# Two more experts' weights through casting DMAs, affine rows one step later, and a new order of the first products

**Profiler page.** One profiled execution on the slowest core, in us unless ns is written; L12 is line 12 of the kernel. 1 busy time (PEld: TensorE's weight loads), 2 busy tenths in 40 slices (PEclk: granted clock), 3 DMA queues, 4 the chain that ended last, 5 costly groups with the idle time before them and its releaser, 6 DMA issues.

```text
span 125.7 us, 2768 instructions
## 1 busy us (share of the span) xinstructions
PE 118.6 (94%) x902; PEld 109.5 (87%) x902; DVE 96.5 (77%) x411; ACT 83.3 (66%) x208; POOL 69.0 (55%) x71
## 2 busy tenths in 40 slices
PE   6995997999899999999999999999999999999990
PEld 3643665889899999999999999999999999999990
DVE  0358899999998999999889899997867239523481
ACT  4288997997898795494957954958446454555500
POOL 2279966998649735640695256407953444444400
PEclk9999999999999999999999999999999999999999
DMA  2999999876991000020000000200000002000002
GB/s 62 220 371 411 407 377 182 141 141 81 198 202 27 3 0 0 0 89 3 3 0 0 5 0 3 83 3 5 0 0 0 5 0 83 0 8 0 0 0 83
DMA packets 3380, 10.05 MB, mean 80 GB/s; under 512 B 396, under 2 KB 868, under 8 KB 3364
## 3 DMA queue, kind: packets, MB, share of 16 engines
q0 software_dynamic: 1296, 4.72, 17.6%
q1 hardware_dynamic: 2068, 5.14, 12.0%
HBM read 8.81 MB, written 1.05 MB: 78 GB/s over the span
## 4 chain that ended last, share of the span: by engine, by line
PE 73%; DVE 18%; issue 2%; POOL 2%; ACT 2%; DVEq 0%; POOLq 0%
PE p_y L485 32%; PE p_h L463 30%; DVE left L895 3%; DVE acc L1080 2%; PE p_y L362 2%; DVE top L903 2%; DVE left L908 1%; DVE above L863 1%; PE p_g L411 1%; PE p_a L387 1%; POOL w_lo L687 1%; PE p_s L346 1%; PE p_x L399 1%; ACT act_waste L556 1%; PE p_s L439 1%
## 5 line engine op out<-in xcount | busy, mean ns | idle before, releaser
L708 POOL TENSOR_TENSOR h_lo<-h_act,h_hi 128x512 fp32r<-128x512 f32 x31 | 40.9, 1321 | 41.5 <-ACT h_hi L596 38.2
L588 ACT ACTIVATE h_act<-p_h,small_sb 128x256 f32<-128x256 f32 x64 | 26.7, 468 | 21.3 <-PE p_h L463 21.1
L463 PE MATMUL p_h<-xt_hi,w_hi 128*128 128x256 f32 x128 | 33.1, 281 | 0.1
L1080 DVE SCALAR_TENSOR_TENSOR acc<-p_y,comb,acc 128x256 f32<-128x256 f32 x55 | 24.0, 475 | 11.6 <-PE p_y L485 10.9
L463 PE MATMUL p_h<-xt_hi,w_lo 128*128 128x256 f32 x128 | 32.9, 279 | 0.0
L485 PE MATMUL p_y<-w_hi,h_hi 128*128 128x256 f32 x126 | 26.0, 287 | 0.4 <-DVE acc L1080 0.4
L463 PE MATMUL p_h<-xt_lo,w_hi 128*128 128x256 f32 x128 | 25.5, 280 | 0.0
L485 PE MATMUL p_y<-w_hi,h_lo 128*128 128x256 f32 x126 | 25.2, 281 | 0.0
L485 PE MATMUL p_y<-w_lo,h_hi 128*128 128x256 f32 x126 | 25.1, 281 | 0.0
L463 PEld LDWEIGHTS p_h<-xt_hi,w_hi 128*128 128x128 f32 x128 | 24.1, 188 | 0.4 <-issue 0.4
L463 PEld LDWEIGHTS p_h<-xt_hi,w_lo 128*128 128x128 f32 x128 | 24.1, 189 | 0.0
(11 more groups left out here) (144 smaller groups left out, 185.0 us busy)
## 6 DMA issues: line engine op xcount, KB each, us to landing
w_lo<-w POOLq DMA_DIRECT2D x6, 512.0 KB, 6.1
w_sb<-w SPq DMA_DIRECT2D x5, 512.0 KB, 7.3
w_hi<-w POOLq DMA_DIRECT2D x3, 512.0 KB, 8.3
x_sb<-x SPq DMA_DIRECT2D x1, 768.0 KB, 10.0
out<-acc SPq DMA_DIRECT2D x3, 256.0 KB, 2.5
x_sb<-x SPq DMA_DIRECT2D x1, 256.0 KB, 3.7
out<-acc SPq DMA_DIRECT2D x2, 128.0 KB, 2.0
attn_sb<-attn SPq DMA_DIRECT2D x1, 192.0 KB, 4.5
```

The costliest lines, as they stand in the source:

```text
L463: last = nc.tensor.matmul(dst, w_[:, e, 0, k, c * P:(c + 1) * P], v[:, b % 2, k, :], start=n == 0, stop=n == len(trio) - 1)
L588: last = nc.scalar.activation(h_act[:, s % 2, c], tiled(p_h[s % 2])[:, c, :], ACT.Gelu, bias=b1_sb[:, e, c:c + 1])
L708: nc.gpsimd.tensor_tensor(h_lo[:, s % (LAG + 1)], h_act[:, s % 2], h_hi[:, s % (LAG + 1)], ALU.subtract).then_inc(h_lo_ready, 1)
L1080: last = nc.vector.scalar_tensor_tensor(acc[:, b % 2, t], tiled(y_bank(s, t))[:, t, :], comb[:, b, t, 0, e:e + 1], so_far, ALU.mult, ALU.add)
```

**Timings so far.**

- median of 3 runs: 127.34 us
- profiled execution, its own time: 127.56 us
- span of its trace: 125.7 us
- PE (TensorE matmul) busy: 118.6 us, 94%
- DVE (VectorE) busy: 96.5 us, 77%
- ACT (ScalarE) busy: 83.3 us, 66%
- POOL (GpSimd) busy: 69.0 us, 55%
- granted TensorE clock: 1.00 in every slice
- chain that ended last: PE 73%, DVE 18%, POOL 2%, ACT 2%, issue 2%
- casting DMA `w_hi<-w`, issue to landing: 8.3 us (median of 3)
- accumulating DMA `w_lo<-w`, issue to landing: 6.1 us (median of 6)

**Computes.**

```python
x = x + attn(ctx_512, layernorm(x))      # sim, its top 76 of 256, sigmoid, symmetrised, blended with layernorm(x)
n = layernorm(x)
probs = softmax(n @ gate_w); score, idx = top_k(probs, 2); score /= sum(score)
combine = einsum('tk,tke->te', score, one_hot(idx, 8)) * alpha
h = gelu(einsum('th,ehi->eti', n, fc1_w) + fc1_b)         # 8 experts, 256 x 256
y = einsum('eti,eih->eth', h, fc2_w) + fc2_b
x = x + einsum('eth,te->th', y, combine)
```

**Change tried.** Experts 6 and 7 move from GpSimd's casts to casting DMAs, whose starts stand behind `weight_rest(2)` and `weight_rest(3)`. ScalarE's `base(b + 1)` moves from step 2 of a batch to step 3. At step 0 all 8 products with `xt_hi` come before the 4 with `xt_lo`; the other steps keep their order.

```diff
--- before.py
+++ after.py
@@ -27,8 +27,8 @@
 REPLACED = -3.0e38
 ROUNDS = 2
 DAMPINGS = (0.8, 0.5)
-POOL_HI = (0, 1, 2, 6, 7)
-CAST_IN = (3, 4, 5)
+POOL_HI = (0, 1, 2)
+CAST_IN = (3, 4, 5, 6, 7)
 WARM_FIRST = 9
 WARM_BEFORE_XN = 14
 B2_AFTER = 4
@@ -452,16 +452,18 @@
                     pe.wait_ge(h_act_ready, s - 1)
                 else:
                     pe.wait_ge(sim_copied, sim_count(BATCHES - 1, TILES - 1))
-                trio = [(w_, xt_hi, k) for k in range(CH) for w_ in (w_hi, w_lo)]
-                trio += [(w_hi, xt_lo, k) for k in range(CH)]
-                for c in range(CH):
-                    dst = tiled(p_h[s % 2])[:, c, :]
-                    for n, (w_, v, k) in enumerate(trio):
-                        if e == 0 and c == 0 and w_ is w_hi:
-
-                            pe.wait_ge(xt_hi_ready if v is xt_hi else xt_lo_ready, b * CH + k + 1)
-                        last = nc.tensor.matmul(dst, w_[:, e, 0, k, c * P:(c + 1) * P], v[:, b % 2, k, :],
-                                                start=n == 0, stop=n == len(trio) - 1)
+                high = [(c, w_, xt_hi, k) for c in range(CH) for k in range(CH) for w_ in (w_hi, w_lo)]
+                low = [(c, w_hi, xt_lo, k) for c in range(CH) for k in range(CH)]
+                if s:
+                    products = [p for c in range(CH) for p in high + low if p[0] == c]
+                else:
+                    products = high + low
+                for n, (c, w_, v, k) in enumerate(products):
+                    if e == 0 and c == 0 and w_ is w_hi:
+
+                        pe.wait_ge(xt_hi_ready if v is xt_hi else xt_lo_ready, b * CH + k + 1)
+                    last = nc.tensor.matmul(tiled(p_h[s % 2])[:, c, :], w_[:, e, 0, k, c * P:(c + 1) * P],
+                                            v[:, b % 2, k, :], start=n == 0, stop=n == len(products) - 1)
                 last.then_inc(h_ready, 1)
 
             def down(s):
@@ -654,6 +656,7 @@
                     nc.scalar.activation(b2_hi[:], b2_sb[:], ACT.Copy).then_inc(b2_hi_ready, 1)
                 if e == 2 and more:
                     sigmoid(b + 1)
+                if e == 3 and more:
                     base(b + 1)
                 if e == 5:
                     comb_hi_of(b)
@@ -728,15 +731,15 @@
                 gate_lo_ready, 1)
             weight_lo(1, 0)
             weight_rest(2)
+            weight_cast_in(6)
             pool.wait_ge(base_sum, 1)
             weight_lo(0, 1)
             weight_rest(3)
+            weight_cast_in(7)
             rstd(veps2, rstd2, 0, ln2_veps, ln2_rstd)
             pool.wait_ge(xn_ready, TILES)
-            weight_hi(6)
             weight_rest(4)
             weight_lo(1, 1)
-            weight_hi(7)
             rstd(veps1, rstd1, 1, ln1_veps, ln1_rstd)
             for s in range(STEPS):
                 b, e = divmod(s, EXPERTS)
```

**Effect.** Run time stayed within half a per cent, down by 0.34%.

With the change the kernel takes 127.06 us (median of 7 runs, 127.02 to 127.40) against 127.52 us (127.17 to 127.60) beside it: ratio 0.9966, 95% interval 0.9952 to 0.9980, so 0.46 us less. The profiled execution took 127.03 us, with a span of 125.2 us.

The account below looks back on a forecast made before the run. TensorE was taken to set the pace from about 22.6 us, after a serial chain of the first batch's normalisation. The terms 0.35 - 0.15 - 0.55 = -0.35 us took 127.34 to 127.0 us, range 126.4 to 127.6.

Parts of the forecast that it names:

- The gap at step 4: TensorE's wait before step 2's down products for VectorE's first accumulation closes, since GpSimd's two weight casts go away: -0.55 us.
- "beside" GpSimd's work: VectorE was late because its two left operations took 1.28 and 1.94 us beside GpSimd's cast and its successors.
- The first products later: Expert 7's DMA start ahead of the second layernorm's power delays the power, xn, its transposes and the first product: +0.35 us.
- Expert 6's start: The start of expert 6's casting DMA falls in idle time of GpSimd and costs nothing.
- High products first: In step 0, eight high products hide the wait of the products that first read xt_lo: -0.15 us.
- The affine rows: ScalarE's rows one step later let step 3's gelu start earlier, but TensorE does not wait for it: nothing.
- The way to a slower time: Expert 6's transfer lands late for ScalarE's copy at 26.1 us, the gap stays, expert 7's start costs 0.7: 127.9 us; slower 0.12.

**Why the prediction was right, and which of its steps were off.**

**The main cause of the gain** is that two casts of 128x1024 left GpSimd at 22 to 26 us. They had made two operations of VectorE (those that write `left`, 128x256 each, in the threshold search of the next batch; "left operations" below) last 1.28 and 1.94 us instead of 0.42, which put its first accumulation at 33.51 us and left TensorE idle for 0.42 us ahead of the down products of step 2. With the change the accumulation starts at 32.10 us and the gap is gone, which is worth 0.66 us by the second pair of these products. With the casting DMAs alone the gap also went (median 127.17 against 127.56 us). With both casts put back on GpSimd, into buffers that nobody reads and with the weights still on their new path, the operations took 1.27 and 1.94 us, the gap was 0.57 us and the kernel took 127.98 us, against 127.53 for the kernel before beside it. The profile names no other wait of TensorE in the loop, before or after, so most of the shift stays to the end (last pair of products 122.28, then 121.74 us).

**The gap at step 4, forecast -0.55 us: right in the mechanism, 0.11 us too small.** VectorE was to come about 1.5 us earlier, and came 1.41 us earlier. The first pair of down products followed the pair ahead of it after 0.23 us instead of 0.82, which is 0.59 us and what the rhythm of the products had promised (0.58), against the 0.42 us of idle time that the profile notes. The second pair gave 0.07 us more, since before the change it came 0.31 us after the first, and now 0.24.

**Both casts needed: the prediction's reason was too loose.** It said that the operations were slow "beside" GpSimd's work. With one spare cast of the same size put into the changed kernel, which ended at 25.70 us, nothing was stretched but the first operation by 0.12 us, and the kernel took 127.16 us. What counts is alignment: a left operation that begins inside one of GpSimd's large passes (a cast of 128x1024, a low part of 128x512) ends 0.28 to 0.30 us after that pass, and the first one's delay pushes the second into the next pass. In the kernel before the first ended at 26.24 us, 0.30 after the cast; the second began at 26.41 us instead of 25.8, inside the low part of step 0 (26.27 to 28.05 us), and ended at 28.35. The Trainium skill states the rule in "SBUF — State Buffer", section "SBUF: two separate sides": VectorE operations with two SBUF inputs and GpSimd operations that read SBUF contend for one pair of ports, and the one that starts first holds it for the whole instruction. By that rule, the trace agrees where the pass is large, and the kernel before holds the control: for the first batch the same left operation reads one of its two inputs from PSUM, began inside a cast of 128x1024 and took 0.42 us all the same. It ended at 12.60 us, 0.02 after the cast and not 0.3.

```profile
11.55 1.03 POOL L676 CAST w_hi<-w_sb 128x1024 fp32r<-128x1024 f32 x1
12.18 0.42 DVE L895 SCALAR_TENSOR_TENSOR left<-above,p_s 128x256 f32<-128x256 f32 x1
```

The accumulation, one of whose inputs is in PSUM, took 0.85 us for two beside a low part (32.10 us) and without one (33.51 us). Where the pass is small the trace does not agree, and the measurement decides: left operations with both inputs in SBUF that began inside the record of the power of 128x2 took 0.41 us (26.17 us with one spare cast, 50.86 us in the kernel before).

**The first products later, forecast +0.35 us: mis-sized.** The start of expert 7's casting DMA ahead of the second layernorm's power delayed the first product by 0.20 us (22.64 to 22.84). The prediction took 0.60 us for this start, from 19.85 us on, and added some time between it and the power, 0.35 us in all. The 0.60 us held (0.57 behind the start ahead of it, 19.78 to 20.35 us), but the records overlap and nothing was added between them: GpSimd was free again 0.15 us after 20.20, when the power had begun before, and the power ended 0.19 us later. With the power put ahead of that start, xn (the second layernorm's result) started 0.24 us earlier but the kernel took 127.04 us, no clear gain: in its trace the clock of TensorE rose to its upper level only at 22.10 us, the transposes ahead of that started 0.20 to 0.24 us apart instead of 0.11 to 0.15, and the first product came at 22.85 us all the same. That this start delays xn is shown; that it costs time is not. Expert 6's start, forecast to cost nothing, cost nothing: it lay at 16.34 to 17.25 us, where GpSimd had stood idle, and VectorE's statistics behind it started at 18.92 us (18.95 before).

**High products first, forecast -0.15 us: right in the sum, wrong as a term of its own.** Step 0 took 1.47 us instead of 1.62. But with the new order alone the kernel took 127.55 us against 127.56: the gap at step 4 was still there, 0.46 us, since VectorE and not TensorE set its end. The gain counts only once the gap is closed: from the first product of the loop to the last pair the changed kernel took 98.90 us, and 99.00 with the casting DMAs alone, so 0.10 of the 0.15 us is seen there. The prediction named it as a term by itself and did not say that it depends on the gap's closing.

**The affine rows, forecast nothing: right.** With ScalarE's affine rows put back in step 2 the kernel took 127.08 us, with them in step 3 127.06.

**The way to a slower time did not happen in the traces.** The prediction feared that expert 6's transfer would land too late for ScalarE's negated copy. It landed at 23.56 us, and the copy started at 26.28, directly behind the work ahead of it. Expert 7's was the closer one: landed at 27.63 us, copied at 28.69. Four single runs took 128.5 to 128.7 us, all in three of the kernels with the new transfers (4 of 32 runs); there was none in the 31 runs of the changed kernel, the one with both spare casts and the one with the affine rows put back, and none in 33 runs of the kernel before. No trace was taken of such a run. A later transfer can come near: with the power put first, the accumulating DMA of expert 5 landed at 35.22 us and its first product started at 35.43, while in the changed kernel it landed at 33.35 us, 2.06 ahead of the product. Whether a late transfer is behind the four is open.

**The size.** +0.20, -0.15 and -0.66 us by the rows make -0.61; -0.54 us is left at the end of the traces, the medians moved by -0.46 us, and the forecast was -0.35 to 127.0 us. Two sizes were off, both to the cautious side: the late start was put 0.15 us too high, the gap 0.11 us too low. That 127.0 still met the measured 127.06 us comes from the starting point: the kernel before took 127.52 us beside the changed one, and 127.34 in the three runs that the prediction started from. That part is luck.

**What to carry to other kernels.**

Where VectorE is late at a gap of the bottleneck engine, look for its operations whose time varies with nothing but the moment, and for a GpSimd pass that spans their start; moving the pass to a DMA can pay though GpSimd itself has time to spare. A gap also hides every gain ahead of it, so close it first and then judge the small ones. Check a named releaser against the code when two engines end within 0.1 us of each other.

**What the runs showed of the hardware that I had not expected.**

The end of a blocked VectorE operation follows the GpSimd pass closely. For operations of 128x256 with both inputs in SBUF: 25.94 to 26.24 and 28.05 to 28.35 us in the kernel before, 25.70 to 25.99 with one spare cast, 35.50 to 35.79 for the mask of the changed kernel, 50.41 to 50.69 for the next batch of the kernel before. One of 128x16 ended only 0.04 us after the pass (36.03 to 36.07 us with both spare casts). It goes the other way too: in the changed kernel the low part of step 3 came 0.10 us after a mask operation had begun and took 1.53 us, against 1.28 to 1.29 for the three ahead of it; all four began after idle time of GpSimd. Other GpSimd records look longer beside VectorE and are not shown to be: the cast took 1.04 us at 21.75 us and 1.36 at 24.58, but the second record begins 0.38 us before the end of the one ahead of it (24.96), and from there it takes 0.98. A one-input VectorE operation, the count with a threshold, took 0.47 to 0.48 us inside GpSimd's passes as well as outside.

TensorE's clock rose to its upper level at a different moment in each trace, from 20.38 us in the kernel before to 22.10 us with the power put first, though the products meant to keep TensorE busy were the same 14. A slice of the page that shows 1.00 ahead of the first record of the clock says nothing of it; the distance between equal products does (0.21 us, then 0.11 for 128x256 on bf16).
